# Two waits in front of the half-0 scan, one carried by an empty vector instruction, and the home of one cell

### What is the reference?

```python
def step(carry, xw_t):
    prev_h, prev_c = carry
    a = xw_t + prev_h @ Wh
    i = sigmoid(a[:, :H]); f = sigmoid(a[:, H:2*H]); o = sigmoid(a[:, 2*H:3*H])
    g = tanh(a[:, 3*H:])
    next_c = f * prev_c + i * g
    next_h = o * tanh(next_c)
    return (next_h, next_c), next_h
...
x = x + lstm(x, h0=cond, Wx, Wh, b)
x = x + einsum('bsi,io->bso', x * ys[:, None, :], weight) * d[:, None, :]
```

### What does the change do?

The wait for `ig0_ready` moves from a place behind the wait for `kept0_ready` to an empty vector instruction in front of it. The cell of half 0 of step 15 moves from SBUF to the PSUM bank `side_ps`, which also holds transposes and layer-2 products. One pair of transposes into that bank moves one step later.

```diff
+        side_ps = pb("side_ps", [P, 512])
         f1_ps = pb("f1_ps", [P, 4, BT, N])
 
-        IG0, IG1, FO, OWN_IG1, IN_SBUF = range(5)
-        CELL0_HOME = (IG1,) * 7 + (IG0,) * 6 + (IG1,) * 2 + (IN_SBUF,)
+        IG0, IG1, FO, OWN_IG1, SIDE, IN_SBUF = range(6)
+        CELL0_HOME = (IG1,) * 7 + (IG0,) * 6 + (IG1,) * 2 + (SIDE,)
...
+            if home == SIDE:
+                return side_ps[:, at:at + SLOTS * N]
...
-        side_ps = pb("side_ps", [P, 512])
...
                 if h == 0:
+                    dve.wait_ge(ig0_ready, t + 1)
+                    nc.vector.engine_nop()
                     dve.wait_ge(kept0_ready, t + 1)
-                    dve.wait_ge(ig0_ready, t + 1)
                 else:
                     dve.wait_ge(cell1_terms, 2 * (t + 1))
                 nc.vector.tensor_tensor_scan(cell_at(t, h), scan_in[r][:, h, 0], scan_in[r][:, h, 1], 0.0,
...
-                if n == 1 and s == 0:
+                if n == 1 and s == 1:
                     pe.wait_ge(demodT_ready, KC)
```

### Where does the old version spend its time?

How to read it: one execution, slowest core, us unless ns; L and a number is a source line. 1 busy time by engine, 2 the same in 40 slices (tenths; PEclk the granted TensorE clock), 3 DMA queues, 4 the chain that set the end, 5 groups by cost and what they waited for, 6 DMA issues and landing times.

```text
span 483.4 us, 31931 instructions
## 1 busy us (share of the span) xinstructions
PE 468.3 (97%) x13148; PEld 421.6 (87%) x13148; DVE 378.0 (78%) x2797; ACT 272.4 (56%) x2126; POOL 7.4 (2%) x19
## 2 busy tenths in 40 slices
PE   9999999999999999999999999999999999999996
PEld 6888989889898888989889898888989889898775
DVE  7778778787777877778787787777778787787776
ACT  3656565565555556565565555556565565555553
POOL 6000000000000000000000000000000000000000
PEclk9999999999999999999999999999999999999999
DMA  7000010000100001000000000000010000000000
GB/s 230 15 4 4 5 26 5 14 17 3 27 5 26 4 5 26 3 27 4 14 16 4 26 5 26 3 5 26 3 27 4 15 16 4 15 5 16 3 5 24
DMA packets 5667, 8.62 MB, mean 18 GB/s; under 512 B 625, under 2 KB 5009, under 8 KB 5521
## 3 DMA queue, kind: packets, MB, share of 16 engines
q1 hardware_dynamic: 5360, 6.44, 4.6%
q10 hardware_dynamic: 160, 0.14, 0.1%
HBM read 4.48 MB, written 2.10 MB: 14 GB/s over the span
## 4 chain that ended last, share of the span: by engine, by line
PE 86%; ACT 7%; DVE 5%; issue 2%; DVEq 0%
PE ig_ps L856 32%; PE fo_ps L856 19%; PE f_ps L856 7%; PE ig_ps L761 6%; PE ig_ps L861 5%; PE fo_ps L761 4%; PE side_ps L776 3%; DVE H_hi L512 3%; ACT scan_in L348 2%; ACT so L352 2%; PE f_ps L761 2%; ACT tc L356 2%; PE f_ps L861 1%; PE fo_ps L861 1%; PE side_ps L954 1%
## 5 line engine op out<-in xcount | busy, mean ns | idle before, releaser
L856 PE MATMUL ig_ps<-H_hi,wh_hi 128*128 128x32 f16 x2550 | 243.2, 180 | 0.0
L856 PE MATMUL ig_ps<-H_hi,wh_lo 128*128 128x32 f16 x2550 | 242.8, 180 | 0.0
L856 PE MATMUL fo_ps<-H_hi,wh_hi 128*128 128x32 f16 x1020 | 158.2, 186 | 10.2 <-DVE H_hi L512 1.7
L856 PEld LDWEIGHTS ig_ps<-H_hi,wh_hi 128*128 128x128 f16 x2550 | 166.2, 96 | 0.0
L856 PEld LDWEIGHTS ig_ps<-H_hi,wh_lo 128*128 128x128 f16 x2550 | 155.7, 96 | 0.0
L856 PE MATMUL fo_ps<-H_hi,wh_lo 128*128 128x32 f16 x1020 | 151.4, 180 | 0.0
L856 PE MATMUL ig_ps<-H_lo,wh_hi 128*128 128x32 f16 x1275 | 147.6, 176 | 0.0
L344 ACT ACTIVATE forget<-fo_ps 128x8 f32<-128x8 f32 x255 | 45.3, 178 | 178.9 <-PE fo_ps L861 178.9
L861 PE MATMUL ig_ps<-H_lo,wh_hi 128*128 128x8 f16 x1275 | 140.9, 167 | 0.0
L856 PEld LDWEIGHTS fo_ps<-H_hi,wh_hi 128*128 128x128 f16 x1020 | 84.4, 96 | 52.4 <-DVE H_hi L512 43.4
L348 ACT ACTIVATE scan_in<-ig_ps 128x16 f32<-128x16 f32 x510 | 99.8, 196 | 18.0
(11 more groups left out here) (157 smaller groups left out, 1200.4 us busy)
## 6 DMA issues: line engine op xcount, KB each, us to landing
out_dram<-o_sb SPq DMA_DIRECT2D x16, 128.0 KB, 2.3
x_in<-in_x_dram SPq DMA_DIRECT2D x15, 128.0 KB, 2.7
wh_sb<-in_L_cond_Wh_dram SPq DMA_DIRECT2D x2, 512.0 KB, 4.6
wx_sb<-in_L_cond_Wx_dram SPq DMA_DIRECT2D x2, 512.0 KB, 6.6
w_sb<-in_L_cond_weight_dram SPq DMA_DIRECT2D x1, 256.0 KB, 7.2
x_in<-in_x_dram ACTq DMA_DIRECT2D x1, 128.0 KB, 5.4
bias_rows<-in_L_cond_b_dram SPq DMA_DIRECT2D x3, 4.0 KB
cond_sb<-in_cond_dram ACTq DMA_DIRECT2D x1, 8.0 KB
```

Of the source, the lines that this page charges most:

```text
L856: return nc.tensor.matmul(to[:, window, :], w[:, k, cols], part[k][:, s % WIN], start=False, stop=True, skip_group_check=True)
```

### How fast was the old version?

| | |
|---|---|
| median of 3 runs | 485.06 us (484.8 to 485.15) |
| profiled execution | 485.21 us, span 483.4 us |
| busy: TensorE, VectorE, ScalarE | 468.3 us (97%), 378.0 us (78%), 272.4 us (56%) |
| granted TensorE clock | 1.0 |
| idle time of the weight load in front of the first F product of a step | 52.4 us, of which 43.4 us ended by `H_hi` (line 512) |
| VectorE waiting for the forget gate (line 344), 60 to 460 us | 75.0 us in 221 steps |
| ScalarE waiting for the last F product (line 861), 60 to 460 us | 154.8 us in 221 steps |

### Faster or slower?

Run time went down by 0.88%.

| | before | after |
|---|---|---|
| median | 485.1 us (6 runs beside the changed kernel) | 480.76 us (480.51 to 480.88, 6 runs) |
| ratio | | 0.9912, 95% interval 0.99 to 0.9925 |
| profiled execution, span | 485.21 us, 483.4 us | 480.88 us, 479.1 us |
| granted TensorE clock | 1.0 | 0.999 |

A forecast was written before the change was run, and what follows sets the result against it. The prediction took the half-0 cycle through VectorE to bound every step. 12 ns times 255 steps, 3.0 us, plus 0.3 us at step 15, took 485.06 to 481.8 us, range 479.7 to 486.0 us.

The forecast's parts named there:

- VectorE's chain for half 0 bounds nearly every step: Cycle from last F product through half 0's scan, tanh and H_hi to the next F products; counts in nearly all 256 steps.
- the first F product follows H_hi of half 0 closely: At the step's end, the first F products start about 0.05 us after H_hi of half 0 has ended.
- the wait instruction costs the scan about 15 ns: Between half 0's product and scan: 0.22 us start to start against 0.21 elsewhere; 10 to 15 ns returns, 3.0 us in all.
- an empty instruction is a cheaper carrier: In front of half 0's scan: an empty vector instruction took 11 to 14 ns in the fill, the sequencer's wait 21 ns.
- waiting for ig0 first costs nothing: In front of half 0's scan: the earlier wait for tanh of i,g is free, coming before the product ends.
- steps 3, 11 and 13 would gain less: Three steps of 16 with half 1's cell in SBUF: less than 10 to 15 ns, H_hi of half 1 having hardly any slack.
- step 15 would bring 0.3 us, at most 0.5: Half 0's cell in PSUM: tanh 35 ns shorter, scan 9 longer, next product 7 shorter; 33 ns times 16, 0.3 us counted.
- The slower rival: At half 0's scan: empty instruction holds it until half 1's product leaves; 20 ns more a step, 490 us; slower: 0.16.
- the small slack of half 1: H_hi of half 1 has hardly any slack in the three steps of 16 with its cell in SBUF, limiting their gain.

### Why was the prediction right, and where its sizes were off?

The main cause of the faster time is the kind of the instruction that carries the second wait in front of the scan of half 0. Before, the sequencer's wait instruction made the scan start 222 ns after the product that it needs; with the empty vector instruction it starts after 199 ns. The product takes 166 ns, so the gap shrinks from 56 to 33 ns, in every step. With the empty instruction alone, the cell of step 15 left in SBUF, the ratio to the kernel before was 0.9915 (0.9899 to 0.9932) against 0.9912 for the whole change. The prediction said 481.8 us; 480.76 us was measured, inside its range of 479.7 to 486.0 us.

- **That VectorE's chain for half 0 bounds nearly every step** held for the kernel before in 13 of every 16 steps; in steps 3, 11 and 13 the chain of half 1 already ended last. What the forecast took as its sign, that the first F product follows H_hi of half 0 closely, does not tell the two apart. Its weight load started 218 to 221 ns after the start of H_hi of half 0 in all 16 kinds of step, and 220 to 222 ns after it in the changed kernel, where half 1 ends last everywhere. What shows it is that half 1 could be made 25 ns longer in eight of 16 steps of the kernel before for 6 ns a step.
- **That the wait instruction costs the scan about 15 ns, of which 10 to 15 would come back, 12 on average: 3.0 us.** That this instruction holds the scan was right; the term was mis-sized. The loss was 22 ns and all of it came back at the scan. The instruction takes 21 ns in the list, but the scan started 65 ns behind its listed start, which came 157 ns after the product's start, once ScalarE's tanh of i,g was done: 222 ns. The forecast read it from starts rounded to 0.01 us, where 0.21 and 0.22 us stood for 209 and 222 ns. H_hi of half 1, at 175 ns, leaves a gap of 34 ns to the scan of line 525; the product left 56 ns. The steps other than 3, 11, 13 and 15 gave 3.83 us.
- **That an empty instruction is a cheaper carrier** is shown twice. Holding the early semaphore, ig0, it is hidden completely. Holding the late one, kept0, it costs 8 ns (scan at 208 ns, 482.11 us), where the sequencer's wait instruction on the same semaphore gave 268 ns and 496.35 us, each in one execution. The Trainium skill, page "VectorE: DVE Perf Modes", section "Two Vector instructions with no wait between them", says that the sequencer handles a wait alone while an `ENGINE_NOP` does reach the engine. By that difference the two kinds could well hand over differently, and the 64 and 8 ns fit it; why the sequencer's wait takes this long is not shown by any run.
- **That waiting for ig0 first costs nothing** was right, but for a plainer reason than that it comes early: the extra instruction held ig0 in the kernel before as well. Of two waits the one written first stayed with the scan and the second went to the extra instruction, in the kernel before and in the one with the order exchanged. The Trainium skill, page "Perfetto Trace Analysis", section "Identifying Dependency Chains", says that such EventSemaphore instructions may be inserted ahead of an instruction that waits on several engines; the 256 of them in the trace before agree, one in front of each half-0 scan. With the order exchanged and the empty instruction left out the kernel took 2.0% longer (496.35 us).
- **That steps 3, 11 and 13 would gain less** was right and too mild: they gained under 2 ns each, 0.07 us in all. Their half-1 chain (scan, tanh, H_hi, H_lo scan, last F product) was already the last to arrive.
- **That step 15 would bring 0.3 us, at most 0.5** counted only the new home. Together with the empty instruction step 15 fell by 47 ns, 0.70 us in all. The home alone took 24 ns off it, 0.4 us, as forecast; the time of that kernel did not show it (ratio 1.0002, interval 0.9993 to 1.0012).
- **The slower rival, an empty instruction that keeps the scan until the other product has left the engine (490 us)**, fell: in the changed kernel the scan starts 38 ns before that product ends, in the median step.

What the forecast left out for the other steps is where the gain stops. It named the small slack of half 1 only for steps 3, 11 and 13. Half 0 became 22 to 23 ns faster, the step 20. The scan of half 1 still starts 416 ns after the product of half 0, and from there to the scan for H_lo of half 1 it took 673 ns before and 671 after. That H_lo scan started 305 ns ahead of the last F product before and 288 after, and 286 to 289 ns is what it showed wherever it came last, as it did in steps 3, 11 and 13 before the change. So half 1 now ends last in every step. Lengthening its chain by 25 ns in half of the steps cost 26 ns a step in the changed kernel (ratio 0.9977 to the kernel before instead of 0.9912) and 6 ns a step in the kernel before (ratio 1.0014). The two misses partly cancelled. With the full 22 ns on all steps but 3, 11 and 13, and the 0.3 us for step 15, the forecast's own sum would have given 480.2 us, below what was measured; with about 15 ns it was above. Both lie inside the range.

### What carries over to other kernels?

Where an instruction on the critical path waits for two semaphores, look for the extra wait instruction in front of it and measure from its listed start to the instruction's start; an empty instruction of that engine can hold the second wait instead. If the sequencer's wait has to stay, write the semaphore that comes last first, so that the instruction itself holds it: the wrong order cost 46 ns a step here. Before counting such a gain in full, measure the slack of the parallel chain, here 17 ns between 305 and 288: what goes beyond it has to be gained in both chains.

### What did the runs show of the hardware that was not expected?

- VectorE's sequencer wait is listed with 21 ns, but the scan behind it started 64 to 65 ns after its listed start, both where that came 157 ns after the product's start and where it came at 204 ns. A shown duration is not the cost of a hand-over.
- An empty vector instruction, listed with 14 ns, was hidden where it held the early semaphore (it is listed 38 ns ahead of the scan's start) and cost 8 ns where it held the last one.
- ScalarE's tanh of 8 columns took 212 to 213 ns from SBUF and 177 ns from PSUM, for the same work; this made a home in SBUF a cost to the step.
- The lengths of steps in the kernels with the empty instruction differ by 5 to 7 ns between traces (1788 in the changed kernel, 1793 with the empty instruction alone), spread over several hand-overs of 1 to 3 ns each. The kernel before varied by as much in time, 485.1 us beside the first and 486.62 us beside the second, so I count it as variation between runs; no run isolates it.
